# Perceiver stack, first phase: order of the transfers, splits and rows of maxima at both of its ends

**Trace summary.** One profiled execution on the slowest core, in us unless ns is written; L12 is line 12 of the kernel. 1 busy time (PEld: TensorE's weight loads), 2 busy tenths in 40 slices (PEclk: granted clock), 3 DMA queues, 4 the chain that ended last, 5 costly groups with the idle time before them and its releaser, 6 DMA issues. The chain is left out here.

```text
span 1729.8 us, 23902 instructions
## 1 busy us (share of the span) xinstructions
PE 1559.3 (90%) x8246; PEld 907.1 (52%) x8248; DVE 1308.5 (76%) x3124; ACT 1149.4 (66%) x2156; POOL 266.4 (15%) x280
## 2 busy tenths in 40 slices
PE   6799999999999789999999999988966678788798
PEld 5466666666666534444444444436545445544676
DVE  3477777777777469999999999986868685496532
ACT  3466666666666379999999999965756434575431
POOL 3332332332333400000000000003000210410000
PEclk9899999999999979999999999988988859889998
DMA  5442442433434385555555555515200540550320
GB/s 170 147 146 101 143 144 101 147 138 107 147 131 138 121 173 132 127 126 122 126 127 129 131 123 122 128 61 203 89 2 0 146 113 1 136 122 1 122 98 25
DMA packets 107790, 197.26 MB, mean 114 GB/s; under 512 B 9237, under 2 KB 15413, under 8 KB 107158
## 3 DMA queue, kind: packets, MB, share of 16 engines
q1 hardware_dynamic: 107670, 195.73, 39.7%
HBM read 128.36 MB, written 54.56 MB: 106 GB/s over the span
## 5 line engine op out<-in xcount | busy, mean ns | idle before, releaser
L569 ACT ACTIVATE mix_probs<-l0x_bank 128x512 f32<-128x512 f32 x1024 | 509.2, 626 | 26.2 <-PE l0x_bank L633 26.2
L394 DVE CUSTOM_DVE_ANT_0 cm_above<-l0x_bank,cm_above 128x256 f32<-128x256 f32 x1024 | 372.9, 421 | 135.1 <-ACT cm_above L333 135.1
L604 DVE TENSOR_TENSOR mix_psums<-mix_psums,mix_probs 128x2048 f32<-128x2048 f32 x192 | 440.1, 2292 | 20.8 <-ACT mix_probs L569 1.2
L333 ACT ACTIVATE cm_above<-l0x_bank 128x512 f32<-128x512 f32 x512 | 279.3, 600 | 131.7 <-PE l0x_bank L430 131.6
L633 PE MATMUL l0x_bank<-l0x_qs,mix_ks 98*128 98x512 f32 x1024 | 282.6, 418 | 13.5 <-DMA l0x_qs<-mix_nm 13.5
L633 PEld LDWEIGHTS l0x_bank<-l0x_qs,mix_ks 98*128 98x128 f32 x1024 | 184.0, 189 | 178.4 <-ACT mix_probs L569 82.8
L654 PE MATMUL l0x_bank<-mix_probs,mix_v 128*32 128x512 f32 x2048 | 246.5, 599 | 0.0
L41 PE MATMUL l0x_bank<-cm_ctx,cm_wk 128*128 128x512 f32 x816 | 225.1, 413 | 5.4 <-issue 4.0
L41 PE MATMUL l0x_bank<-cm_wv,cm_ctx 128*128 128x512 f32 x816 | 226.5, 414 | 0.0
L41 PEld LDWEIGHTS l0x_bank<-cm_ctx,cm_wk 128*128 128x128 f32 x816 | 143.9, 189 | 62.3 <-issue 37.1
L41 PEld LDWEIGHTS l0x_bank<-cm_wv,cm_ctx 128*128 128x128 f32 x816 | 145.1, 190 | 56.7 <-issue 31.5
(11 more groups left out here) (349 smaller groups left out, 1743.0 us busy)
## 6 DMA issues: line engine op xcount, KB each, us to landing
mix_ks<-ctx_keys SPq DMA_DIRECT2D x192, 256.0 KB, 4.3
ctx_keys<-cm_k_cut SPq DMA_DIRECT2D x34, 1024.0 KB, 4.3
cm_ctx_raw<-ctxT SPq DMA_DIRECT2D x34, 512.0 KB, 6.9
ctx_values<-cm_v SPq DMA_DIRECT2D x17, 1024.0 KB, 5.6
mix_v<-ctx_values SPq DMA_DIRECT2D x64, 256.0 KB, 2.7
w_raw<-L_ffn_w SPq DMA_DIRECT2D x8, 1024.0 KB, 9.8
at_ks<-ctx_keys SPq DMA_DIRECT2D x12, 256.0 KB
gu_raw<-L_ffn_w_gate SPq DMA_DIRECT2D x3, 1024.0 KB, 5.3
```

Of the source, the lines that this page charges most:

```text
L333: nc.scalar.activation(above[n % MX_SLOTS][:], bank[:, b:b + 2, HALF:], ACT.Relu).then_inc(max_cut, 1)
L394: nc.vector.tensor_tensor_reduce(out=rest, in0=bank[:, b + j, 0:HALF], in1=rest, scale=1.0, scalar=-FAR, op0=ALU.add, op1=ALU.max, accum_o ...
L569: nc.scalar.activation(probs[n % NPROBS][:, j, t, :], bank[:, i % RING, :], ACT.Exp, scale=SCALE).then_inc(ring_read, 1)
L604: nc.vector.tensor_tensor(total[:], total[:], p[:, :, t, :], ALU.add).then_inc(tile_added, 1)
```

**Timings so far.**

| | before |
|---|---|
| median of 3 executions | 1734.38 us (1730.19 to 1738.14) |
| the profiled execution: time, span | 1731.54 us, 1729.8 us |
| mean granted TensorE clock | 0.941 |
| TensorE matmul busy | 1559.3 us (90%) |
| VectorE busy | 1308.5 us (76%) |
| ScalarE busy | 1149.4 us (66%) |
| GpSimd busy | 266.4 us (15%) |

**Computes.**

```python
x = x + _L0_xattn_ref(_layernorm(x), ctx_1024, ctx_1024, W_q, W_k, W_v, W_o)
...
x = x + _L1_xattn_ref(_layernorm(x), ctx_1024, ctx_1024, Wq, bq, Wk, bk, Wv, bv, Wo, bo)   # causal: 512 of the keys

def _L0_xattn_ref(query, key, value, W_q, W_k, W_v, W_o):
    q, k, v = proj(query, W_q), proj(key, W_k), proj(value, W_v)      # 16 heads of 32
    scores = jnp.einsum('bhqd,bhkd->bhqk', q, k) / sqrt(32)
    p_attn = jax.nn.softmax(scores, axis=-1)
    x = jnp.einsum('bhqk,bhkd->bhqd', p_attn, v)
    return x.transpose(0, 2, 1, 3).reshape(B, S, D_MODEL) @ W_o.T
```

**Change tried.**

- `make_constants` no longer has a block of its own; its instructions go into the block of the first phase.
- x is loaded in four pieces with a semaphore each. VectorE splits query weights and x in turns, and the query product is taken by steps of the contraction, each waiting for its own pieces only. ScalarE splits the whole first chunk before it reads the queries.
- The twelve transfers that stack the queries are issued behind the loads of the second chunk, and nothing in the first phase waits for them.
- In round 15 the second layer's key weights are loaded ahead of the store of the round's keys. The stores of the added round's keys and values move to SyncE's program of the mixing.
- A small Exp on ScalarE in the added round. The maxima are reduced into a tile `mx` of the first phase, half of the heads in the added round and half behind it.
- In the mixing, SyncE waits for less before it loads keys and values 0 and 1; the rows of maxima are written by 2 transfers (from 16 partitions) and not 8; the order of SyncE is loads 0 and 1, rows of maxima, second keys, loads 2 and 3, second values.

```diff
 def make_constants(nc, keep, s, block):
-        block = stack.enter_context(nc.Block())
...
-def normalise(nc, dve, act_done, s, x, normed, stats, n_done):
+def normalise(nc, dve, act_done, s, x, normed, stats, n_done, loaded=()):
     for t in range(KT):
+        after(dve, loaded[t:t + 1])
         dve.bn_stats(st[:, t, :], x[:, t, :]).then_inc(n_done, 1)
...
+        def store_second_keys(sp):
+            for part, made in ((0, k_hi_n), (1, k_lo_n)):
+                sp.wait_ge(made, KT * (CHUNKS + 1))
+                sp.dma_start(Q.keys[part]..., f32(k_cut[CHUNKS % 2][part][:, :, 0:CHUNK])).then_inc(k_stored[CHUNKS % 2], 16)
+        def store_second_values(sp):
+            sp.wait_ge(v_n, KT * (CHUNKS + 1))
+            sp.dma_start(Q.values..., v[CHUNKS % 2]...).then_inc(v_stored[CHUNKS % 2], 16)
...
-                sp.dma_start(x[:], rows(I["x"])).then_inc(x_in, 16)
+                for t in range(KT):
+                    sp.dma_start(x[:, t, :], I["x"][P * t:P * t + P, :]).then_inc(x_in[t], 16)
...
-                sp.wait_ge(q_lo_n, KT)
-                for j in range(HPG):
-                    for b, part in enumerate((q_hi, q_hi, q_lo)):
-                        sp.dma_start(f32(qs[DH * b:DH * b + DH, :, j, :]), f32(part[DH * j:DH * j + DH, :, :])).then_inc(stacked, 16)
...
                     nc.scalar.copy(ctx[0][0][:, k, :], ctx_raw[:, k // HALF_TILES, k % HALF_TILES, :]).then_inc(cut_hi, 1)
+                for k in range(KT):
                     act.wait_ge(q_full, k + 1)
                     nc.scalar.copy(q_hi[:, k, :], bank[:, k, :]).then_inc(q_hi_n, 1)
...
                     nc.vector.tensor_tensor(wq[1][:, k, :], raw[0][:, k, :], f32(wq[0][:, k, :]), ALU.subtract).then_inc(wq_lo, 1)
-                for k in range(KT):
                     dve.wait_ge(xt_hi, k + 1)
                     nc.vector.tensor_tensor(xt[1][:, k, :], bank[:, 4 + k, :], f32(xt[0][:, k, :]), ALU.subtract).then_inc(xt_lo, 1)
...
-                pe.wait_ge(wq_lo, KT)
-                pe.wait_ge(xt_lo, KT)
-                for m in range(KT):
-                    cols = slice(P * m, P * m + P)
-                    split_product(nc.tensor, bank[:, m, :], lambda k: wq[0][:, k, cols], ...).then_inc(q_full, 1)
+                for k in range(KT):
+                    pe.wait_ge(wq_lo, k + 1)
+                    pe.wait_ge(xt_lo, k + 1)
+                    for m in range(KT):
+                        cols = slice(P * m, P * m + P)
+                        ins = split_product(nc.tensor, bank[:, m, :], lambda _: wq[0][:, k, cols], ..., steps=1, start=k == 0, stop=k == KT - 1)
+                        if k == KT - 1:
+                            ins.then_inc(q_full, 1)
...
-        prepared = [(q_lo_n, KT), (wk_lo, KT), (wv_lo, KT), (stacked, 16 * 3 * HPG)]
+        prepared = [(q_lo_n, KT), (wk_lo, KT), (wv_lo, KT)]
         def _(sp):
-            after(sp, prepared)
-            for c in range(CHUNKS + 1):
+            for c in range(CHUNKS):
                 (loads of the next chunk, as before)
+                if c == 0:
+                    sp.wait_ge(q_lo_n, KT)
+                    (the twelve transfers that stack the queries)
+                if c == CHUNKS - 1:
+                    sp.wait_ge(cut_lo, KT * (CHUNKS + 1))
+                    sp.dma_start(second_raw, rows(I["L1_xattn_Wk"])).then_inc(second_in, 16)
                 for part, made in ((0, k_hi_n), (1, k_lo_n)):
                     (store of the keys)
                 if c == CHUNKS - 1:
-                    sp.wait_ge(cut_lo, KT * (CHUNKS + 1))
-                    sp.dma_start(second_raw, rows(I["L1_xattn_Wk"])).then_inc(second_in, 16)
                     sp.wait_ge(second_lo, KT)
                     sp.dma_start(second_raw, rows(I["L1_xattn_Wv"])).then_inc(second_in, 16)
...
+                if c == CHUNKS:
+                    act.wait_ge(keep["ones_made"], 1)
+                    nc.scalar.activation(Q.warm[:], keep["ones"][:, 0:1], ACT.Exp)
...
+                    if c == CHUNKS and m == 1:
+                        dve.wait_ge(max_read, 4 * quad_number(CHUNKS - 1, 2, 0))
+                        for t in range(KT):
+                            nc.vector.tensor_reduce(Q.mx[:, t, 0:HEADS // 2], mxc[:, t, 0:HEADS // 2, :], AX.X, ALU.max).then_inc(Q.maxed, 1)
...
+            dve.wait_ge(max_read, 2 * PAIRS * CHUNKS)
+            for t in range(KT):
+                nc.vector.tensor_reduce(Q.mx[:, t, HEADS // 2:], mxc[:, t, HEADS // 2:, :], AX.X, ALU.max).then_inc(Q.maxed, 1)
...
             pe.wait_ge(wk_lo, KT)
-            pe.wait_ge(q_lo_n, KT)
+            pe.wait_ge(xt_lo, KT)
... (context_mixing, SyncE)
-            after(sp, done)
+            after(sp, Q.ctx_free + Q.keys_stored)
             load(0)
+            load(1)
             sp.wait_ge(chained, 3)
-            for g in range(G):
-                for part in range(2):
-                    r = 3 * DH + part
-                    sp.dma_start(f32(qs[r:r + 1, g, :, :]), f32(nm[g:P:DH, part, :])).then_inc(rows_in, 16)
-            for n in range(1, UNITS):
+            after(sp, Q.stacked)
+            for part in range(2):
+                r = 3 * DH + part
+                sp.dma_start(f32(qs[r:r + 1, :, :, :]).rearrange("o g j t -> o (g j) t"), f32(nm[0:HEADS, part, :])).then_inc(rows_in, 16)
+            Q.store_second_keys(sp)
+            after(sp, maxima_taken)
+            load(2)
+            load(3)
+            Q.store_second_values(sp)
+            for n in range(NKV, UNITS):
+                if n == CHUNKS:
+                    after(sp, Q.second_keys + Q.second_values_stored)
                 load(n)
... (context_mixing, VectorE and TensorE)
-            for t in range(KT):
-                nc.vector.tensor_reduce(mx[:, t, :].rearrange("p (j r) -> p j r", j=HPG)[:, :, 0:G], ...).then_inc(maxed, 1)
-            after(dve, Q.second_stored)
+            after(dve, Q.second_keys)
-            pe.wait_ge(set_up, SET_UP)
-            pe.wait_ge(maxed, KT)
+            pe.wait_ge(Q.maxed, 2 * KT)
             for t in range(KT):
-                ins = nc.tensor.transpose(bank[:, 0, t * P:(t + 1) * P], mx[:, t, :], ident[:])
+                ins = nc.tensor.transpose(bank[0:HEADS, 0, t * P:(t + 1) * P], Q.mx[:, t, :], ident[:])
             ins.then_inc(maxima_full, 1)
             for t in range(1, KT):
                 Q.second_values(pe, t)
+            pe.wait_ge(set_up, SET_UP)
-            pe.wait_ge(rows_in, 16 * 2 * G)
+            pe.wait_ge(rows_in, 16 * 2)
```

More of the change, by code:

```diff
@@ L43, in split_product, with make_constants, _ @@
     return ins
-def make_constants(nc, keep):
-    from contextlib import ExitStack
+def make_constants(nc, keep, s, block):
     ident, made, spread = keep["ident"], keep["ident_made"], keep["spread"]
-    with ExitStack() as stack:
-        spread_made = stack.enter_context(nc.semaphore("spread_made"))
-        ones_made = stack.enter_context(nc.semaphore("ones_made"))
-        block = stack.enter_context(nc.Block())
[L55 to L71, removed]
+    spread_made, ones_made = s.sem("spread_made"), s.sem("ones_made")
+    keep["ones_made"] = ones_made
+    @block.gpsimd
+    def _(pool):
+        nc.gpsimd.memset(ident[:], 0.0).then_inc(made, 1)
+        nc.gpsimd.memset(keep["ones"][:], 1.0).then_inc(ones_made, 1)
+        pool.wait_ge(made, 1)
+        nc.gpsimd.affine_select(out=ident[:], in_=ident[:], compare_op=ALU.not_equal, fill=1.0, base=0,
+                                pattern=[[-1, P]], channel_multiplier=1).then_inc(made, 1)
+    @block.vector
+    def _(dve):
+        dve.wait_ge(made, 2)
+        for g in range(HPG):
+            nc.vector.tensor_copy(spread[:, g, :].rearrange("p (j i) -> p j i", j=HPG),
+                                  ident[:, g:P:DH].unsqueeze(2).to_broadcast([P, HPG, DH])).then_inc(spread_made, 1)
+        dve.wait_ge(spread_made, HPG)
 class Scope:
@@ L164, in __init__ @@
         self.mxc = s.sb("mxc", [P, KT, HEADS, CHUNKS], F32)
+        self.mx = s.sb("mx", [P, KT, HEADS], F32)
+        self.warm = s.sb("warm", [P, 1], F32)
+        self.maxed = s.sem("maxed")
         self.keys = nc.dram_tensor("ctx_keys", (2, HEADS // HPG, P, CTX + CHUNK), F32).ap()
@@ L192, in context_maxima @@
         room(0)
-        x_in, wq_in, wk_in, wv_in = s.sem("x_in"), s.sem("wq_in"), s.sem("wk_in"), s.sem("wv_in")
+        x_in, wq_in, wk_in, wv_in = [s.sem(f"x_in{t}") for t in range(KT)], s.sem("wq_in"), s.sem("wk_in"), s.sem("wv_in")
         ctx_in, cut_hi, cut_lo = [s.sem(f"ctx_in{i}") for i in range(2)], s.sem("cut_hi"), s.sem("cut_lo")
@@ L203, in context_maxima @@
         k_diff, max_full, max_cut, max_read = s.sem("k_diff"), s.sem("max_full"), s.sem("max_cut"), s.sem("max_read")
-        Q.stored = [(stacked, 16 * 3 * HPG), (k_stored[1], 16 * CHUNKS), (v_stored[1], 8 * CHUNKS), (v_full, KT * CHUNKS)]
-        Q.second_stored = [(k_stored[0], 16 * CHUNKS + 32), (v_stored[0], 8 * CHUNKS + 16), (second_lo, 2 * KT)]
```

(100 more changed lines are left out.)

**Effect.** The edit saved 2.5% of the run time.

| | before | after |
|---|---|---|
| median, 4 executions each on the same chip | 1732.29 us (1730.19 to 1738.14) | 1687.54 us (1686.42 to 1695.45) |
| ratio, 95% interval | | 0.9746 (0.9706 to 0.9786) |
| span of the profiled execution | 1729.8 us | 1685.1 us |
| mean granted TensorE clock | 0.941 | 0.952 |
| TensorE matmul busy | 1559.3 us | 1550.7 us |

A forecast was written before the change was run, and what follows sets the result against it. TensorE was taken to set the first phase's pace, losing time only at seams: start 20, added round 4 and end 15.5 us sum to 39.5, less 2 for colliding transfers, giving 1697 us, between 1687 and 1711 (faster 0.96).

The forecast's parts named there:

- The second chunk's 12.9 us of idle TensorE: Start of first phase: chunk loaded ahead of the twelve query transfers, so the 12.9 us wait goes nearly whole, 1 us slower restart.
- The prologue would be 6.5 us shorter: Start: first load about 2 us earlier without the constants' block, splits and query product reordered; about 6.5 us.
- 4 us of waiting for the second layer's key weights: Added round: weights sent ahead of the 2 MB store of keys arrive in time, ending TensorE's 4.0 us wait.
- The end would give 15.5 us: End of first phase: 13.5 us waiting for rows of maxima, 1 of half-early reductions, 1.3 of table; about 15.5 us.
- The later stages only shift: Stages behind the first phase: they only shift, with no gain of their own in the sum.
- 2 us were taken off for transfers that now collide: Deduction of 2 us from the summed gain, for transfers that now collide.
- The rival, that with the gaps closed the granted clock would fall to eight tenths: First phase, 545 us: clock falls from nine tenths to eight, costing some 65 us, about 1760 us; given little, slower 0.02.

**Why the prediction was right, and where its terms were off.**

The main cause of the 44.7 us (1732.3 to 1687.5 us, ratio 0.9746) is the order of transfers on the one queue that SyncE issues: in three places something that TensorE needed soon stood behind transfers that nobody needed soon. Put back one at a time in the changed kernel, the trace lost 14.7 us (queries stacked before the second chunk is loaded), 6.4 us (second layer's key weights behind the store of the keys) and 13.1 us (stores of the added round before the rows of maxima), 34 us together. By the median times, each against the kernel before measured beside it, they cost about 13, 5 and 11 us. All three were forecast as the way in which the time would fall.

- *The second chunk's 12.9 us of idle TensorE would go nearly whole, with 1 us of restart.* Right in kind. TensorE now has no gap there. The stretch fell by 14.7 us and not 13.9, the gap and 1.8 us behind it, because the matmuls behind the gap had run at half clock: granted 0.50 from 50 to 57 us and 0.77 from 57 to 66, and 1.00 throughout in the changed kernel.
- *The prologue would be 6.5 us shorter, 2 of them from the block of constants.* 5.9 us in the pair of profiles: the first load left at 0.74 us and not 2.77, the first key product started at 25.7 and not 31.6. With the old prologue put back it started at 29.9, against 25.6 to 27.2 in all kernels with the new one. So some 3.5 us are the prologue's (29.9 less the mean of 26.4); block and order were not tried apart. About 1.5 us come from TensorE no longer waiting for the low part of the queries before the key product (a wait of 1.45 us before): the forecast had read that start as held by the query product itself. The rest is the luck of one start: it follows the arrival of the last piece of x, whose statistics VectorE began at 6.6 us in the profiled execution of the changed kernel, and between 6.3 (first key product at 25.6) and 8.0 us (at 27.2) in the five other traces of this prologue.
- *4 us of waiting for the second layer's key weights would go.* The wait did go; the stretch fell by 4.7 us, and grew by 6.4 with the load alone put back: behind a gap of the same 4 us the clock was granted at 0.69 there and at 0.82 before.
- *The end would give 15.5 us: 13.5 of waiting for the rows of maxima, 1 of reductions and 1.3 of table.* This term was the most undersized: 18.2 us. Its parts add up to 15.8 and were rounded down. In the two traces the wait for the rows gave 13.7 us and the first exponential's table 1.5, as forecast; the value products start 1.6 us sooner behind the round's first product (5.9 us before, 4.3 after), where 1 was forecast; and the three products take 8.43 us and not 9.86. These 1.4 us stood nowhere in the sum: before, TensorE had waited 2.3 us just ahead of them, and the clock was granted at 0.73 from 591 to 596 us. Tried one at a time, the order of the stores gave 13.1 of the 18.2 us, the number of row transfers 1.0 (8 in place of 2), the early Exp 1.45; the other 2.6 us were not tried apart.
- *The later stages only shift.* Not wholly. The mixing was 2.1 us shorter, and 1.5 of them can be seen: before, its first scores and value products ran behind the gap of 13.5 us at a clock of 0.50 (614 to 622 us), and ScalarE waited 1.49 us for scores behind its first 16 exponentials; in the kernel after the clock is 1.00 and ScalarE goes through these exponentials without a wait. Such a wait depends on more than the gap, as with the stores put first it did not appear behind 12.7 us, and with the queries stacked first one of 1.28 us appeared without a gap. What follows the mixing was 1.0 us longer, which is no effect: the same code took 570 to 578 us in eight traces.
- *2 us were taken off for transfers that now collide.* This step failed: no wait of TensorE shows such a cost. At the start the changed kernel moves the second chunk beside the query transfers (232 GB/s from 27 to 36 us) and TensorE does not wait for it; at the end the rows of maxima arrive under the value products. Without that deduction, and with the end at its measured size, the sum is 42.2 us, within 3 us of the measured gain. With it the forecast was 7 us too high, and that the median still fell into the range, by 0.5 us where single executions spread over 9, is in part luck.
- *The rival, that with the gaps closed the granted clock would fall to eight tenths and cost 65 us.* The other way round: the mean grant rose from 0.941 to 0.952, and it was 1.00 in every stretch read between the start and 1105 us. The rival was set aside because no slice was said to tie the clock to the gaps, which was a misreading: the slices of the clock before show 8 and 7 just where the two long gaps end. Its price was also too low, as the clock was at 1.00 between the gaps and not at nine tenths. The Trainium skill says in "TensorE: Matmul & The Clock Gate", section "What's actually happening": "the default state is throttled, and activity releases the throttle." The trace agrees at the gap, with 0.50 in the idle 50 to 57 us and 1.00 in the same stretch of the program without the gap. It is not the whole account here: with the queries stacked first the grant fell to 0.50 from 594 to 596 us, though no row shows TensorE idle in the 14 us before.

The early Exp works because ScalarE's copies behind it need no other table: between it (562.05 us) and the first exponential (572.63 us) there are four copies and no table load. The Trainium skill states this in "ScalarE: Activation LUTs", section "Table sets: the hidden batching unit": functions such as copy and relu are part of every set.

What stays open: why the clock stays low for longer behind one gap than behind another of the same length, why it fell once without a gap, and what sets the variation of up to 8 us in the rest of the program.

**What to carry to other kernels.**

Where all transfers leave through one in-order queue, list them with the time at which each is *needed* and the time at which its own condition is met, and look for any that stands behind one needed later, or behind one whose condition comes later; here putting three such places back cost 34 us, of a gain of 45. Count a gap of TensorE dearer than its length, since TensorE restarts at half clock: 1.8 and 2.4 us more behind gaps of 12.9 and 12.3, 0.7 and 2.5 behind two of 4. Where another engine sets the pace behind it, the extra may vanish or stay: ahead of the mixing, where ScalarE leads, a gap of 12.7 us cost it 0.4 us beyond itself, and behind one of 13.5 us it waited another 1.5. Judge a part worth 1 to 5 us by the lengths of stretches between fixed points of the program, not by the total: with the old prologue put back one execution ran as fast as the changed kernel, only because unrelated code was 4.1 us shorter in it.

**What was not expected of the hardware.**

- A gap of 3.90 us (with the key weights put back behind the store) was followed by a grant of 0.69 over the next 5 us looked at and cost 2.5 us beyond itself; one of 4.0 us at the same place in the kernel before was followed by 0.82 and cost 0.7.
- With the queries stacked first, the clock was granted at 0.67 and then 0.50 over 4 us at the head of the mixing, with TensorE shown busy throughout; in the changed kernel the same matmuls ran at 1.00.
- The time from issue to landing of the same two 32 KB transfers was 3.1 us with idle transfer engines and 7.4 us with loads of keys and values in flight. Issuing grows too: three key loads took SyncE 3.69 us right behind 2 MB of stores, and 1.38 us where loads had been going out one behind another (from 611 us on in the kernel before).
- The start of the first key product varied from 25.6 to 27.2 us among six kernels with the same prologue, with the arrival of the last of four loads of x, and the code behind the mixing took from 570 to 578 us. Both are more than some of the effects looked for here.
